# GpSimd in place of VectorE forms the sums T1 to T4 of a graph layer's reloaded blocks

## The diff under test

The sums of each later visit's group (visits 1 to 14) are formed on GpSimd, behind its issue of the edge load of step 11 and ahead of that of step 12, with the same three operations and the same semaphores. VectorE no longer forms them at step 6. The split of the sums moves from step 9 to step 11 on ScalarE and from step 11 to step 13 on VectorE. The sums of visit 0 and of the group at step 3 of visit 1 stay on VectorE.

```diff
--- before.py
+++ after.py
@@ -282,6 +282,19 @@
                 pool.dma_start(raw_tiles(group.raw), columns(pair, count)).then_inc(group.loaded[0], 16)
 
 
+            def sum_blocks(group):
+                raw, t, summed = group.raw, group.sums, group.formed * 3
+                pool.wait_ge(*group.loaded)
+                pool.wait_ge(t_ready, group.formed)
+
+                nc.gpsimd.tensor_tensor(t[:, :, 0:2], raw[:, :, RAW_B12:RAW_B22 + 1:2], raw[:, :, RAW_B11::-1],
+                                        ALU.subtract).then_inc(t_summed, 1)
+                pool.wait_ge(t_summed, summed + 1)
+                nc.gpsimd.tensor_tensor(t[:, :, 2], raw[:, :, RAW_B22], t[:, :, 0], ALU.subtract).then_inc(t_summed, 1)
+                pool.wait_ge(t_summed, summed + 2)
+                nc.gpsimd.tensor_tensor(t[:, :, 3], t[:, :, 2], raw[:, :, RAW_B21], ALU.subtract).then_inc(t_summed, 1)
+
+
             def merge(c, half, count):
                 pool.wait_ge(combined, COMBINES * FIRST + COMBINES * c + count)
                 pool.wait_ge(copied, COPIES * FIRST + COPIES * c + COPIES)
@@ -321,6 +334,9 @@
             for v in range(1, VISITS):
                 for t in range(STEPS):
                     load_edges(v, t)
+
+                    if t == STEPS - 5 and v < VISITS - 1:
+                        sum_blocks(later_group(v, v % CHUNKS))
                     if v > FIRST and t == SLOTS - 1:
                         pool.wait_ge(spilled, 16 * CHUNKS)
                         merge(v - FIRST - 1, C11, 5)
@@ -662,7 +678,7 @@
                     if group is not None:
                         if t == 7:
                             split_blocks(group)
-                        if t == 9:
+                        if t == 11:
                             split_sums(group)
                     if c_done is not None:
                         if t == 2:
@@ -922,11 +938,9 @@
                         if t == 5:
                             split_sums(first_group(group_of(STEPS)))
                     if group is not None:
-                        if t == 6:
-                            sum_blocks(group)
                         if t == 9:
                             split_blocks(group)
-                        if t == 11:
+                        if t == 13:
                             split_sums(group)
                     if c_done is not None:
                         if t == 4:
```

## What the kernel has to compute

```python
# x: 8192 x 256 f32, adj: 8192 x 8192 int32 of 0 and 1, U: 256 x 256 f32
a = adj.astype(jnp.float32)
deg = jnp.sum(a, axis=0)
agg = jnp.einsum('ji,jd->id', a, x) / deg[:, None]
h = jax.nn.relu(jnp.einsum('id,kd->ik', agg, U))
out = layernorm(x + h)          # over the last axis, eps 1e-5
```

## The kernel as it stood

| what | value |
|---|---|
| time before, median of 3 | 904.15 us (903.9 to 904.55) |
| the profiled execution, its own time | 904.32 us |
| its span in the trace | 902.5 us |
| TensorE busy, matmuls | 889.8 us (99%), 3968 |
| VectorE busy | 807.4 us (89%) |
| ScalarE busy | 657.4 us (73%) |
| GpSimd busy, DMA issues for the most part | 211.3 us (23%) |
| mean granted clock of TensorE | 0.996 of full speed |
| VectorE's three operations for one group's sums | 0.684, 0.425 and 0.426 us |

### One profiled run, no edit

One profiled execution on the slowest core, in us unless ns is written; L12 is line 12 of the kernel. 1 busy time (PEld: TensorE's weight loads), 2 busy tenths in 40 slices (PEclk: granted clock), 3 DMA queues, 4 the chain that ended last, 5 costly groups with the idle time before them and its releaser, 6 DMA issues. The chain is left out here.

```text
span 902.5 us, 12820 instructions
## 1 busy us (share of the span) xinstructions
PE 889.8 (99%) x3968; PEld 732.6 (81%) x3968; DVE 807.4 (89%) x1174; ACT 657.4 (73%) x889; POOL 211.3 (23%) x296
## 2 busy tenths in 40 slices
PE   8999999999999999999999999999999999999995
PEld 7888888888888888888888888888888888888884
DVE  4879999898989899898989999999999999999886
ACT  6887667676767666776667787777877777778674
POOL 6312212131222222131223113121121221311302
PEclk9999999999999999999999999999999999999998
DMA  9999989899897979899897999999989999899961
GB/s 140 175 152 164 126 116 121 111 107 110 116 121 110 121 108 121 102 114 114 115 121 92 129 171 95 146 138 126 150 122 137 143 121 148 131 129 147 96 178 53
DMA packets 100001, 113.67 MB, mean 126 GB/s; under 512 B 6832, under 2 KB 95664, under 8 KB 98800
## 3 DMA queue, kind: packets, MB, share of 16 engines
q0 software_dynamic: 73584, 81.02, 86.4%
q1 hardware_dynamic: 26368, 31.99, 11.4%
HBM read 297.53 MB, written 16.78 MB: 348 GB/s over the span
## 5 line engine op out<-in xcount | busy, mean ns | idle before, releaser
L471 PE MATMUL acc<-s_ring,t_parts 128*128 128x512 f32 x3360 | 789.3, 394 | 0.3 <-ACT s_ring L551 0.2
L471 PEld LDWEIGHTS acc<-s_ring,t_parts 128*128 128x128 f32 x3360 | 629.5, 188 | 136.3 <-DVE s_ring L755 4.1
L755 DVE TENSOR_TENSOR s_ring<-edges 128x1536 fp32r<-128x1536 uint8 x240 | 421.1, 1754 | 53.0 <-PE acc L471 43.0
L559 ACT ACTIVATE s_ring<-edges 128x1024 fp32r<-128x1024 uint8 x240 | 253.6, 1057 | 169.1 <-DVE edges L749 100.6
L271 POOL DMA_DIRECT2D edges<-adj x255 | 185.0, 747 | 587.5 <-DVE deg_bytes L764 435.0
L551 ACT ACTIVATE s_ring<-edges 128x1024 fp32r<-128x1024 uint8 x256 | 268.0, 1047 | 9.9 <-DMA edges<-adj 6.2
L764 DVE TENSOR_TENSOR deg_bytes<-deg_bytes,edges 128x512 uint16 (+1 forms) x256 | 107.4, 419 | 2.3
L749 DVE TENSOR_TENSOR edges<-edges 128x1024 uint16<-128x1024 uint16 x128 | 87.6, 685 | 2.4 <-DMA edges<-adj 1.6
L600 ACT ACTIVATE x_raw<-rows,neg_mean 128x256 f32<-128x256 f32 x56 | 28.6, 510 | 46.0 <-DVE neg_mean L851 45.8
L430 PE MATMUL acc<-s_ring,t_parts 128*128 128x512 f32 x192 | 49.3, 391 | 1.7 <-ACT s_ring L551 1.7
L430 PEld LDWEIGHTS acc<-s_ring,t_parts 128*128 128x128 f32 x192 | 35.8, 188 | 9.7 <-ACT s_ring L551 2.5
(11 more groups left out here) (78 smaller groups left out, 327.9 us busy)
## 6 DMA issues: line engine op xcount, KB each, us to landing
edges<-adj POOLq DMA_DIRECT2D x255, 256.0 KB, 11.3
c_first<-c_sb SPq DMA_DIRECT2D x8, 1024.0 KB, 3.8
x_raw<-x SPq DMA_DIRECT2D x14, 512.0 KB, 10.6
x_raw<-x SPq DMA_DIRECT2D x56, 128.0 KB, 7.2
c_sb<-c_first POOLq DMA_DIRECT2D x14, 512.0 KB, 7.3
out<-rows SPq DMA_DIRECT2D x56, 128.0 KB, 5.9
x_raw<-x POOLq DMA_DIRECT2D x5, 512.0 KB, 14.7
c_sb<-x POOLq DMA_DIRECT2D x4, 512.0 KB, 16.7
```

The lines of the kernel that those rows point to most:

```text
L471: done = nc.tensor.matmul(acc[b][:, :], t_parts[:, place_of(v, t), part * PRODUCTS + f, :], s_ring[:, ring, s, :], start=(t == 0 and part ...
L559: nc.scalar.activation(s_ring[:, ring, S1:A22 + 1, :], edges[:, slot, 2:5:2, :], ACT.Copy).then_inc(converted, 1)
L755: nc.vector.tensor_tensor(s_ring[:, ring, S3:S4 + 1, :], edges[:, slot, 1:4, :], edges[:, slot, 0:3, :], ALU.subtract).then_inc(subtracted, 1)
```

## Timing with the edit

The kernel now needs 1.4% more time.

The changed kernel takes 917.86 us (median, 917.65 to 918.0) against 904.35 us of the kernel before on the same chip: 1.0143 of it, with a 95% interval of 1.0131 to 1.0156. The forecast was 908.6 us with a range to 912.8 us. It is slower, as forecast, but by 13.5 us in place of 4.5 us.

A forecast was written before the change was run, and what follows sets the result against it. TensorE was taken to bound the kernel where the change acts. Terms: -0.4 (freed VectorE time) + 5.4 (later split) + 0.3 (engines slowing each other) - 0.8 (visits keeping slack) = +4.5 us, 908.6 us; range 904.2 to 912.8 us.

The forecast's parts named there:

- the later split: Boundary of visits 9 to 14: VectorE's moved split costs 0.9 us each, 5.4 us, less 0.8 us where slack remains.
- the price of GpSimd beside VectorE: Steps 4 to 6: the engines slowing each other costs some tenths per visit, mostly hidden by VectorE's slack; +0.3 us in all.
- The freed 1.5 us: VectorE's sums leave step 6; only the 0.44 us gap at step 7 of visit 1 lies behind: about -0.4 us, once.
- GpSimd's own time: The sums' 1024 columns on GpSimd take about 3.1 us, estimated from 0.79 us for 256; edge loads have more slack.

## Afterwards

### Why the prediction was right in direction and wrong in size

The main cause of the 13.5 us is that GpSimd's three operations and VectorE's operations with two SBUF inputs hold each other up, one waiting until the other has ended, in the steps in which VectorE is behind. With GpSimd's operations cut to 4 of 128 columns of each block (the other sums left out), in the same place and with the same waits, the kernel took 907.82 us in place of 917.86; with the splits at their old steps the same cut took it from 914.0 to 903.9 us. That is 10 us both times. The rest is the later split of the sums, some 4 us.

- **The failed step: the price of GpSimd beside VectorE.** The prediction allowed "some tenths per visit" at steps 4 to 6, said that VectorE's slack hides most of it, and added 0.3 us in all. It measured 10.1 us. Two things were wrong. A count of 0.42 us became one of 1.51 us, a subtraction of 1.76 us one of 2.29, the next count 0.95: about 2.15 us of VectorE's time in one visit, more than the 1.54 us that the sums had cost it. In visit 13 the three became 2.17, 2.17 and 0.96 us, some 2.75 us more. And the slack was not there: in visit 6 of the kernel before, VectorE has no wait from the subtraction of step 4 (334.49 us) to that of step 9 (347.97 us), so the hold-up came before the saving at step 6 could help. Gaps of 0.55 to 1.15 us and of some 0.3 us opened at steps 5 and 6 in visits 2 to 7, and in late visits the addition of step 6 came late, ScalarE's rectification stood behind the conversion that waits for it, and TensorE lost 0.7 to 0.8 us at a projection.
- **Where the hold-up falls decides.** With the sums three edge loads later the same operations hold VectorE up nearly as long (1.52, 1.22 and 2.08 us for 0.42, 0.68 and 1.76), but where it would have waited for TensorE; the kernel took 909.26 us.
- **The later split: right, mechanism and size.** The prediction said that moving VectorE's 1.22 us of splitting from step 11 to 13 carries about 1.05 us to the boundary of visits 9 to 14 and costs 5.4 - 0.8 = 4.6 us. That move alone took the kernel from 905.07 to 909.44 us, 4.4 us; with GpSimd's work cut it was 3.9 us, from 903.9 to 907.82. It is 0.65 to 0.72 us for each of the six visits, where the prediction took 0.9 us and then 0.8 us off in all. The gaps are at the boundary, as expected, at steps 0 and 1 (0.38 and 0.58 us in visit 13, for 0.41 us before), and the first half was not touched.
- **The freed 1.5 us: small, as forecast, but partly by luck.** Forecast was -0.4 us, since the gaps at steps 1 and 4 lie ahead of step 6 and would stay. With only that left of the change the kernel took 903.9 us for 905.07, -1.2 us, with an interval of -0.2 to -1.9. The gap of 0.44 us at step 7 of visit 1 went, as forecast. What was not forecast nearly cancels: the gaps ahead of step 6 shrank too (0.34 us at step 1 of visit 2 to nothing, 0.29 us at step 4 of visit 6 to 0.16), and gaps of 0.44 to 0.46 us stood at the start of visits 11 to 14, where 0.41 and 0.19 us had stood in two of them. Why was not tried.
- **GpSimd's own time: right.** The estimate of 3.1 us for the three operations, taken from another operation of GpSimd with one tensor input, answers to 1.3 + 0.8 + 0.8 = 2.9 us at their shortest. Together with the hold-up they lasted 4.7 us (338.71 to 343.41). The edge loads behind them went out later, but VectorE's additions waited 1.9 us in all for edges, where it was 1.6 us.
- **The sum.** 10.1 + 3.9 - 1.2 = 12.8 us, beside 13.5 us measured; the medians of the kernel before differ by 0.7 us between the sets of runs (904.35 and 905.07 us). The two costs add up: 914.0 + 907.82 - 903.9 = 917.9 us is the time of the changed kernel.

The Trainium skill states the rule that was missing from the sum: in "SBUF — State Buffer", section "Who interferes with whom", a VectorE instruction with two SBUF inputs contends with a GpSimd instruction that reads SBUF, not with one that only writes it; by its section "Summary: rules for kernel authors" the second one to issue is blocked until the first has finished. The traces agree that one waits for the other's end, and that writing alone does no harm: 1.51 us for a 0.42 us count that ends 0.28 us behind GpSimd's operation, up to 2.04 us for a GpSimd operation that can take 0.35 us, and 0.42 us beside memsets. Which of the two comes second can't be read from the start times of the profile: an operation of GpSimd that started 0.26 us ahead of a subtraction ended 0.06 us behind it.

### What to carry to other kernels

Before work is moved to GpSimd to unload VectorE, ask whether it reads SBUF while VectorE runs operations with two SBUF inputs: here 1.54 us saved on VectorE in a visit brought back 2.15 us of waiting, and 2.75 in a late visit. If it is moved all the same, put it where VectorE waits for somebody else, which here was worth 8.6 us. Look for that place in the idle time before VectorE's own instructions. Beware of the catch-up steps behind the start of a visit, which have none (here steps 4 to 8 of visit 6), and of moving work towards the end of a visit: the later split cost 3.9 to 4.4 us in this way.

### What the runs showed of the hardware

The profile counts the wait for the other engine as duration, not as idle time: VectorE's busy share rose from 89% to 90% with 42 instructions fewer, and the operations of GpSimd that were cut to 16 columns (4 of each block) spread from 0.35 to 2.04 us. A group whose maximum lies far above its median, such as the counts at 0.410, 0.419 and 2.269 us (shortest, median, longest), is the sign to look for. ScalarE's operations beside both engines kept their 1.04 to 1.06 us, and VectorE's reciprocal, which reads PSUM (`acc`) and not SBUF, kept its 0.20 us beside GpSimd's second operation in visit 13.
